# Causal mask of the attention weights: an affine select on GpSimd instead of matmuls into the scores

**Trace summary.** One profiled execution on the slowest core, in us unless ns is written; L12 is line 12 of the kernel. 1 busy time (PEld: TensorE's weight loads), 2 busy tenths in 40 slices (PEclk: granted clock), 3 DMA queues, 4 the chain that ended last, 5 costly groups with the idle time before them and its releaser, 6 DMA issues. The chain is left out here.

```text
span 1996.2 us, 28066 instructions
## 1 busy us (share of the span) xinstructions
PE 1571.0 (79%) x10220; PEld 686.2 (34%) x10220; DVE 1216.1 (61%) x1973; ACT 985.7 (49%) x2143; POOL 382.9 (19%) x581
## 2 busy tenths in 40 slices
PE   2499777976896698869987699887999889941598
PEld 1144333433443343322222232222322232211598
DVE  3466555644664475857765578666777678512365
ACT  0055443543454355546765366654676566730243
POOL 3002103200320022011100131002210020004466
PEclk8599888978998798979998799988999899975799
DMA  4110120113011201211123100121011200017531
GB/s 132 72 47 28 70 99 33 44 67 97 22 51 73 83 33 67 94 56 62 74 80 125 57 33 28 70 81 40 33 43 70 82 33 12 12 56 241 181 90 52
DMA packets 66722, 135.73 MB, mean 68 GB/s; under 512 B 9786, under 2 KB 44861, under 8 KB 61645
## 3 DMA queue, kind: packets, MB, share of 16 engines
q1 hardware_dynamic: 63264, 125.55, 18.4%
q0 software_dynamic: 3328, 8.41, 1.2%
HBM read 85.95 MB, written 55.61 MB: 71 GB/s over the span
## 5 line engine op out<-in xcount | busy, mean ns | idle before, releaser
L753 DVE TENSOR_REDUCE NM<-slot 128x1 f32<-128x1024 f32 (+7 forms) x1024 | 976.1, 986 | 444.8 <-PE slot L545 333.9
L714 ACT ACTIVATE PT<-stb 128x512 f32<-128x512 f32 (+3 forms) x1792 | 879.5, 554 | 728.4 <-PE stb L638 456.6
L545 PE MATMUL slot<-KALL,QALL 96*128 96x512 bf16 (+3 forms) x1664 | 503.7, 372 | 50.5 <-DMA QALL<-q_scratch 24.1
L607 PE MATMUL OB<-PT,VG 128*32 128x512 f32 (+3 forms) x3584 | 450.8, 576 | 4.9 <-ACT PT L714 4.2
L638 PE MATMUL stb<-QALL,KALL 99*128 99x512 bf16 x1280 | 407.7, 393 | 24.9 <-PEq L289 12.1
L638 PEld LDWEIGHTS stb<-QALL,KALL 99*128 99x128 bf16 x1280 | 109.3, 99 | 347.8 <-ACT PT L714 243.2
L545 PEld LDWEIGHTS slot<-KALL,QALL 96*128 96x128 bf16 x1664 | 151.2, 102 | 205.9 <-DVE NM L753 62.6
L540 PE MATMUL slot<-KALL,QALL 96*128 96x128 bf16 x512 | 120.0, 235 | 108.9 <-DMA QALL<-q_scratch 36.7
L853 POOL TENSOR_SCALAR NMP<-NM 128x16 bf16<-128x16 f32 x64 | 13.2, 206 | 803.7 <-DVE NM L753 729.4
L632 PE MATMUL stb<-QALL,KALL 99*128 99x128 bf16 x512 | 111.6, 230 | 29.3 <-PEq L289 18.9
L540 PEld LDWEIGHTS slot<-KALL,QALL 96*128 96x128 bf16 x512 | 51.8, 101 | 216.3 <-issue 117.1
(11 more groups left out here) (116 smaller groups left out, 1133.1 us busy)
## 6 DMA issues: line engine op xcount, KB each, us to landing
KALL<-k_scratch SPq DMA_DIRECT2D x32, 576.0 KB
QALL<-q_scratch SPq DMA_DIRECT2D x96, 192.0 KB
heads_scratch<-OT SPq DMA_DIRECT2D x32, 512.0 KB, 3.7
sorted_scratch<-in_no_token SPq DMA_DIRECT2D x8, 962.5 KB
XS<-sorted_scratch SPq DMA_DIRECT2D x40, 192.5 KB, 2.4
q_scratch<-parts SPq DMA_DIRECT2D x48, 128.0 KB, 2.1
k_scratch<-parts SPq DMA_DIRECT2D x7, 768.0 KB, 3.6
NUM<-heads_scratch SPq DMA_DIRECT2D x8, 512.0 KB, 4.8
```

The lines of the kernel that those rows point to most:

```text
L545: last = nc.tensor.matmul(slot(it)[:, c:e], w, KS[g][0:MROW, j, c:e], start=True, stop=True)
L607: last = nc.tensor.matmul(OB[32 * j:32 * j + 32, off:HALF], VG[g][:, kt, j, :], PT[:, n % 2, j, off:HALF], start=(kt == 0), stop=(kt == la ...
L714: nc.scalar.activation(PT[:, n % 2, j, off:HALF], stb[:, m % 3, off:HALF], ACT.Exp, scale=SCALE).then_inc(exp_done, 1)
L753: emptied(nc.vector.tensor_reduce(NM[:, half, at:at + 1], slot(it)[:, 0:keys], AX.X, ALU.max, negate=True), it)
```

**Old kernel.**

| | before |
|---|---|
| median of 3 runs | 2002.54 us (2001.13 to 2006.38) |
| the profiled execution: its span | 1996.2 us |
| PE (TensorE matmul) busy | 1571.0 us, 79% |
| DVE (VectorE) busy | 1216.1 us, 61% |
| ACT (ScalarE) busy | 985.7 us, 49% |
| POOL (GpSimd) busy | 382.9 us, 19% |

**Reference program.**

```python
B, T, C = x.shape          # 4, 1024, 128
H, dk = 16, 8
attn = jnp.einsum('bhqd,bhkd->bhqk', q, k) / math.sqrt(dk)
causal = jnp.triu(jnp.full((T, T), -jnp.inf, dtype=attn.dtype), k=1)
attn = jax.nn.softmax(attn + causal, axis=-1)
scores = jnp.einsum('bhqk,bhkd->bhqd', attn, v)
```

**Patch.** The diagonal tiles no longer get a second matmul that adds a large negative number to the masked scores (`idb` x `mask_k`); with it goes the separate matmul for the queries behind the diagonal tile, so that each head's scores are one matmul. The exponential is taken of unmasked scores. GpSimd then sets the masked weights of all four heads to zero, in place in `PT`, after the last exponential of the step, and `weigh` of a diagonal step waits for it. In GpSimd's queue the mask of a step stands ahead of the items of that step. The mask in the maxima (`idb` x `mask_q`) stays.

```diff
@@ tensor, weigh
+                        if n in diagonal:
+                            pe.wait_ge(masked, diagonal.index(n) + 1)
                         for j in range(HG):
                             last = nc.tensor.matmul(OB[32 * j:32 * j + 32, off:HALF], VG[g][:, kt, j, :],
@@ tensor, the scores
-                            if diag:
-                                nc.tensor.matmul(o[:, off:off + P], w, QS[g][:, half, j, off:off + P], start=True, stop=False)
-                                last = nc.tensor.matmul(o[:, off:off + P], idb[:], mask_k, start=False, stop=True)
-                                if off + P < HALF:
-                                    last = nc.tensor.matmul(o[:, off + P:HALF], w,
-                                                            QS[g][:, half, j, off + P:HALF], start=True, stop=True)
-                            else:
-                                last = nc.tensor.matmul(o[:, off:HALF], w, QS[g][:, half, j, off:HALF],
-                                                        start=True, stop=True)
-                            last.then_inc(st_full, 1)
+                            nc.tensor.matmul(o[:, off:HALF], w, QS[g][:, half, j, off:HALF],
+                                             start=True, stop=True).then_inc(st_full, 1)
@@ gpsimd
-                    for it in (it for _, items in ticks for it in items):
-                        if it[0] == "split":
+                    def mask_weights(step, n):
+
+                        off = step[3]
+                        pool.wait_ge(exp_done, HG * (n + 1))
+                        tile = PT[:, n % 2, :, off:off + P]
+                        nc.gpsimd.affine_select(out=tile, in_=tile, pattern=[[0, HG], [1, P]], base=0,
+                                                channel_multiplier=-1, compare_op=ALU.is_ge, fill=0.0)\
+                            .then_inc(masked, 1)
+
+                    todo = []
+                    n = 0
+                    for step, items in ticks:
+                        if step is not None:
+                            if n in diagonal:
+                                todo.append(("mask", step, n))
+                            n += 1
+                        todo += items
+                    for it in todo:
+                        if it[0] == "mask":
+                            mask_weights(*it[1:])
+                        elif it[0] == "split":
```

More of the change, by code:

```diff
@@ L272, in build_kernel @@
         vg_done = isem("vg_done")
+        masked = isem("masked")
         stack_in = [isem(f"stack_in{g}") for g in range(G)]
@@ L307, in build_kernel @@
         idb = sb("idb", [P, P], BF16, att)
-        MASKS = sb("MASKS", [P, 2, P], BF16, att)
-        mask_q, mask_k = MASKS[:, 0], MASKS[:, 1]
+        mask_q = sb("mask_q", [P, P], BF16, att)
         NM = sb("NM", [P, 2, 16], F32, att)
@@ L317, in build_kernel @@
         AT = sb("AT", [P, T], F32, att)
-        late_loads = [(MASKS[:], masks), (KALL[STACK:KROWS].rearrange("p g h t -> p (g h t)"), key_rows),
+        late_loads = [(mask_q[:], masks[:, 0]), (KALL[STACK:KROWS].rearrange("p g h t -> p (g h t)"), key_rows),
                       (QALL[STACK:MROW].rearrange("p g s h t -> p (g s h t)"), key_rows[0:MROW - STACK])]
@@ L359, in iteration @@
             per_group = n_steps // G
+            diagonal = [n for n, step in enumerate(step for step, _ in ticks if step is not None) if step[4]]
             def slot_of(it):
@@ L541, in do_max @@
                                              start=True, stop=False)
-                            last = nc.tensor.matmul(slot(it)[:, at:at + P], idb[:], mask_q, start=False, stop=True)
+                            last = nc.tensor.matmul(slot(it)[:, at:at + P], idb[:], mask_q[:], start=False, stop=True)
                         for c in range(0, min(at, keys), HALF):
```

**Forecast.** It took TensorE's ordered queue and the loop from scores through exponential to weighing to bind the kernel; 51 us of stall less 31 us gave +20, so 2002.5 + 20 + 6, rounded to 2026 us, 8 times in 10 between 1990 and 2065 us.

**Outcome.** Run time went up by 2.9%.

The changed kernel takes 2059.55 us in the median (2057.66 to 2063.23), against 2002.02 us for the kernel before in the same comparison: a ratio of 1.0292, with a 95% interval of 1.0270 to 1.0315. It is slower by 57 us. The profiled execution has a span of 2061.2 us, 65 us more than that of before. The mean granted clock of TensorE fell from 0.883 to 0.868 of full speed.

A forecast was written before the change was run, and what follows sets the result against it.

The forecast's parts named there:

- the loop through the exponential: From the scores of a step's last head through the exponential to the weighing; said to hold back the next last head.
- the removed matmuls give back 31 us: TensorE's queue: 512 mask matmuls at 0.06 us each, 0.24 us per diagonal step, at most 31 us over 128 steps.
- holds the weighing up by 0.4 us a step, 51 us: Diagonal steps: the weighing waits for GpSimd's select, a mean stall of 0.4 us, 51 us for 128 steps.
- The slack in the step that the prediction read: Step weighed at 510.32: first exponential starts at 509.34, ends near 509.8, leaving 0.5 us; weighing would come some 0.6 us later.
- GpSimd's queue adds 6 us: First group of a causal iteration: a mask stands behind a waiting addition, up to 3 us each, half of 12 us lasting.
- the side that had been given 0.62: Whole kernel: slower by over 0.3%, chance 0.62; within 0.3% had 0.14, faster by over 0.3% had 0.24.
- 2002.5 + 20 + 6: Kernel before, 2002.5 us; stall of 51 less 31 us for removed matmuls, +20 us; GpSimd's queue, 6 us.
- the stall: Diagonal steps: TensorE's weighing held up by the select, 0.4 us in the mean, 51 us for 128 steps.

**Why the prediction was wrong in its size, though not in its direction.**

**What happened.** The change made the kernel slower by 57 us (2002.0 to 2059.55 us, ratio 1.0292). The main cause is GpSimd's in-order queue. Each select makes GpSimd wait for the exponentials of its own step, and work that had nothing to do with it, the later ones of the five pieces in which GpSimd cuts the next sequence's keys into bf16 parts, stood behind and between the selects. Before, this cut ran in 9.1 us as soon as its input was there; after, it was spread over 20.2 us (times of the third causal iteration). The store and the loads that follow take 22 us in both, so in each of the four causal iterations TensorE waited 10 to 12 us longer for the new stacks of queries and keys (23 us in place of 12 in the first three, 19 in place of 7.5 in the fourth), 104.9 in place of 60.8 us in all. Two runs show it from both sides. With the cut's five pieces moved together ahead of the selects, and nothing else changed, the kernel took 2017.1 us, 42.5 us less. With only GpSimd's waits put into the kernel before, and no select at all, it took 2044.9 us, 41 us more than before. The rest of the loss, some 14 us, is TensorE's wait for the select ahead of the weighing. A part of both costs, 13 us by an estimate, came by the clock: in the causal iterations TensorE worked 130 us at the lower of its two clock levels, against 97 us before.

**That TensorE's queue and the loop through the exponential bind the kernel.** This was true of the diagonal steps and incomplete: once in each iteration TensorE also waits for loads that GpSimd's work sets off. The prediction read one stretch of steps and not that wait, 12.4 us long before the change.

**That the removed matmuls give back 31 us.** Wrong. With them put back, the changed kernel took 2065.0 us, 5.5 us more (7 us, each against the kernel before that ran beside it), and with the cut in one piece 2018.0 us against 2017.1 us, 0.9 us more; neither is clear of the scatter. The price of 0.06 us each was read rightly from the distance of two starts: without them TensorE was busy for 30 us less (1595.0 to 1565.0 us). But the sum took it for granted that TensorE's time passes on to the end, and the profiles show 20 to 23 us of it come back as waits: with the cut in one piece, for the weights ahead of the weighing (24.9 to 30.2 us), for the stacks (57.0 to 61.8 us), for the output of the attention (71.1 to 76.0 us) and for VectorE's maxima (57.6 to 61.6 us).

**That a select costs about 0.9 us and holds the weighing up by 0.4 us a step, 51 us.** The mechanism was right and the size too large. The select took 0.64 us. TensorE waited for it 36 times in 128 steps, 19.6 us, and its waits ahead of the weighing grew by 26.5 us in all. Of the 19.6 us, 18.0 fell in steps that weigh 128 or 256 queries; in the wider ones TensorE's other work lay over it, which is read from the profile and was not tested. Cutting the select to one column (0.20 us), with the mask matmuls kept and the cut in one piece, took the time from 2018.0 to 2001.2 us: the select's duration was worth 16.8 us, or 14 us with each kernel against the kernel before that ran beside it. The slack in the step that the prediction read was smaller than it took: the first of the four exponentials there has 512 columns and lasts 0.60 us, not 0.44, and leaves 0.38 us in place of 0.5. So the loss came out small not because that step had more room, but because in most steps TensorE did not wait.

The Trainium skill, GPSIMD Engine Reference, section 4.1 (Engine selection), says that GpSimd runs operations with one input at roughly line rate and is about twice as slow as VectorE in those with two. For two inputs the trace agrees: `RES<-RES,Y` over 1024 elements per partition took GpSimd 2350 ns and VectorE 1226 ns. With one input GpSimd took 1.05 us for 1024 elements and 0.64 us for the select's 512; no such operation stands on both engines here.

**That GpSimd's queue adds 6 us.** This is the step that failed. It looked at one direction only, a select that stands behind older work and comes late. The other direction, older work that stands behind a select and has to wait for a step that isn't reached yet, cost 42.5 us. The steps from kernel to kernel are 42.5 us for the torn key cut, 14 to 17 us for the select's duration and 1 to 7 us back for the matmuls, from 2002 us to between 2051 and 2061 us. That this meets the 2059.55 us is no proof by itself, since the kernels form a chain whose differences have to add up; the proof apart from the chain is the run with GpSimd's waits alone, 41 us.

The Trainium skill, Perfetto Trace Analysis, section Per-instruction lifecycle, under Tensor Engine Instruction, calls the execution queue of GpSimd strict first in, first out. The trace agrees: with the waits alone, the third piece of the cut, whose input was ready, started only when the wait ahead of it was over, 8.65 us later.

**The result against the range.** 2059.55 us lies inside 1990 to 2065 us and on the side that had been given 0.62. The forecast move was 23.5 us and the measured one 57 us. (The prediction's terms, 2002.5 + 20 + 6, make 2028.5 us and not the 2026 us that it rounded to; nothing hangs on it.) Two errors of the sum nearly cancelled by luck, 34 to 37 us too much for the stall and 24 to 30 us too much for the matmuls, and the queue's 36 us were left. That the time still lies in the range is not to the credit of the mechanism: the 42.5 us were not in the account.

**What to carry to other kernels.**

When an operation that waits for a pipeline step is put into an in-order queue, ask first what stands behind it and whom that work releases; before the change GpSimd was busy for 19% of the span, and that said nothing of it. Work with a long tail behind it (here a cut, a store and loads, 22 us from the store on) belongs ahead of such waits. Even with the cut ahead of the selects the change did not pay, 2017.1 us against 2003.5 us. Count removed matmuls at the distance of two starts at most, and look for the waits that can take it up: here 20 to 23 of 30 us came back as waits.

**What was not expected of the hardware.**

A select over 4 elements per partition took 0.20 us and one over 512 took 0.64 us: 0.2 us are fixed, and the elements cost 0.85 ns each ((639 - 205) / 508), by an estimate from these two sizes. GpSimd's operation with one input (`TENSOR_SCALAR`) gives nearly the same, 0.83 ns ((1047 - 206) / 1008). Waits in GpSimd's queue without an instruction of their own cost 41 us, nearly the 42.5 us that the torn key cut cost with the selects there.
